# Eight-head graph attention with layer norm: P transposed on VectorE and through SBUF transfers instead of on TensorE

## What was changed

TensorE no longer transposes P. VectorE transposes `t_p` in 32x32 blocks into `blocks`; sixteen transfers inside SBUF per tile, of 64 KB each, move the blocks to their partitions in `p_turned`, eight issued by sync and eight by ScalarE; ScalarE makes the high part and GpSimd the low part, both reading runs of 32 columns. The values of a tile are computed three tiles behind its scores. K of a head (eight projections and the first Q) is projected in one burst ahead of the head's first tile, V (eight times two projections) in one ahead of its fourth, with K and V of one head in SBUF and five weight slots. All scores and projections share a ring of six PSUM banks; values have two banks. The mask is one transfer of 1 MB per tile, issued by ScalarE; `adj` passes through two chunk buffers in place of four, and after the first tile each mask tile is built during the scores of the tile before. All 128 tiles are unrolled. The normalisation at the end is all on VectorE, after the last tile's moments.

Cut to its core (`-` lines are left out but for the transposes):

```diff
-                def turn(g):
-                    for j in range(TPB):
-                        mm = nc.tensor.transpose(pt_bank[g % 2][:, j * P:(j + 1) * P],
-                                                 t_p[:, (TPB * g + j) * P:(TPB * g + j + 1) * P], ident[:])
-                    mm.then_inc(turned, 1)
+LAG = 3
+RING = 6
+SLOTS = 5
...
+                # sync
+                def load_w(upto):
...
+                        if n >= SLOTS:
+                            sp.wait_ge(projected, nth[w_keys[n - SLOTS]] + 1)
...
+                def load_adj(a):
...
+                    if a >= 2:
+                        sp.wait_ge(m_chunk, a - 1)
+                    sp.dma_start(adj_chunk[a % 2], adj_rows[t // 2, t % 2][:, q * BANK:(q + 1) * BANK]
+                                 ).then_inc(adj_loaded[a % 2], 16)
...
+                def shuffle(tau, i):
+                    if i == 0:
+                        sp.wait_ge(turned, tau + 1)
+                    if tau:
+                        sp.wait_ge(p_lo, 4 * (tau - 1) + i + 1)
+                    for j in range(QUADS // 2):
+                        sp.dma_start(p_turned[quad(j), i * BANK:(i + 1) * BANK],
+                                     blocks[tau % 2][quad(i), j * BANK:(j + 1) * BANK]).then_inc(shuffled[i], 16)
...
+                    for i in range(QUADS):
...
+                        if tau:
+                            shuffle(tau - 1, i)
+                        if h == 0 and t + 1 < TILES:
+                            load_adj((t + 1) * BANKS + i)
...
+                # TensorE
+                for tau in range(ALL + LAG):
+                    h, t = divmod(tau, TILES)
+                    if tau < ALL and t == 0:
...
+                        for c in range(C):
+                            project_x(("k", h, c))
+                        project_x(("q", h, 0))
+                    if tau < ALL and t == VALUES_FROM:
+                        pe.wait_ge(wout_lo, h + 1)
+                        for c in range(C + 1):
+                            if c < C:
+                                project_x(("vt", h, c))
+                            if c:
+                                wait_emptied(("vt", h, c - 1))
+                                project(("v", h, c - 1), vt_split[(c - 1) % 2], w_out)
+                    for g in range(BANKS):
+                        if tau < ALL:
+                            scores(tau, g)
+                            if g == 1 and t % 2 == 0 and t <= LAST_Q:
+                                project_x(("q", h, t // 2 + 1))
...
+                        if tau >= LAG:
+                            values(tau - LAG, g)
...
+                # GpSimd
+                def lo_p(tau, i):
+                    hi, lo = (by_chunk(p_split[tau % 2][:, part])[:, :, i, :] for part in (HI, LO))
+                    pool.wait_ge(p_hi, 4 * tau + i + 1)
+                    nc.gpsimd.tensor_tensor(lo, p_turned[:, i * BANK:(i + 1) * BANK].rearrange(
+                        "p (j b) -> p j b", b=QUAD), hi.bitcast(F32), ALU.subtract).then_inc(p_lo, 1)
...
+                # ScalarE
+                def hi_p(tau, i):
...
+                    act.wait_ge(shuffled[i], 64 * (tau + 1))
+                    nc.scalar.activation(by_chunk(p_split[tau % 2][:, HI])[:, :, i, :],
+                                         p_turned[:, i * BANK:(i + 1) * BANK].rearrange("p (j b) -> p j b", b=QUAD),
+                                         ACT.Copy).then_inc(p_hi, 1)
...
+                # VectorE
+                def turn(tau):
...
+                    dve.wait_ge(exp_done, tau + 1)
+                    nc.vector.transpose(blocks[tau % 2][:].rearrange("p (q j b) -> p j q b", q=QUADS, b=QUAD),
+                                        t_p[:].rearrange("p (j q b) -> p j q b", q=QUADS, b=QUAD)
+                                        ).then_inc(turned, 1)
...
+                for tau in range(ALL + LAG + 1):
+                    h, t = divmod(tau, TILES)
+                    if tau > LAG:
+                        add_y(tau - LAG - 1)
...
+                    elif 1 <= tau <= ALL:
+                        turn(tau - 1)
+                    for b in range(BANKS):
+                        if tau < ALL:
+                            score(tau, b)
+                            if b == 0 and tau:
+                                denominator(tau - 1)
...
+                            if b == BANKS - 1:
+                                row_max(tau)
+                            if tau + 1 < TILES and t != VALUES_FROM:
+                                build(t + 1, b)
```

More of the change, by code:

```diff
@@ L122, in graph_attention_layernorm @@
[L122 to L128, removed]
+        ln = sbuf("ln", [P, 144])
@@ new lines, in graph_attention_layernorm @@
+        bn = ln[:, 0:6]
+        mean_var = ln[:, 8:8 + 2 * TILES].rearrange("p (t s) -> p t s", s=2)
+        var_eps, std, rstd, newton, inv = (ln[:, 64 + i * TILES:64 + (i + 1) * TILES] for i in range(5))
+        y_bank = [ctx.enter_context(nc.psum_tensor(f"y_bank{i}", [P, BANK], F32)) for i in range(2)]
+        bank = [ctx.enter_context(nc.psum_tensor(f"bank{i}", [P, BANK], F32)) for i in range(RING)]
+        ident_filled, ident_ready = sem("ident_filled"), sem("ident_ready")
+        x_loaded = sem("x_loaded")
@@ L205, in lo_of @@
[L205 to L223, removed]
@@ new lines, in graph_attention_layernorm, with in_order @@
+        w_order = {}
+        def in_order(key):
+            give_home(key)
+            if key[0] in ("k", "q", "vt"):
+                w_order[key] = len(w_order)
+        VALUES_FROM = LAG
+        LAST_Q = 2 * (C - 2)
+        TURN_X = LAST_Q + 1
+        in_order(("x", 0))
+        for tau in range(ALL):
+            h, t = divmod(tau, TILES)
+            if t == 0:
+                for c in range(C):
+                    in_order(("k", h, c))
+                in_order(("q", h, 0))
+            if t == VALUES_FROM:
+                for c in range(C + 1):
+                    if c < C:
+                        in_order(("vt", h, c))
+                    if c:
+                        in_order(("v", h, c - 1))
+            for b in range(BANKS):
+                in_order(("s", tau, b))
+                if b == 1 and t % 2 == 0 and t <= LAST_Q:
+                    in_order(("q", h, t // 2 + 1))
+                if b == 1 and t == TURN_X and h + 1 < H:
+                    in_order(("x", h + 1))
@@ new lines, in _ @@
+                loaded = [0]
+                def load_w(upto):
+                    while loaded[0] < min(upto, len(w_keys)):
+                        n = loaded[0]
+                        loaded[0] = n + 1
+                        key = w_keys[n]
+                        if n >= SLOTS:
+                            sp.wait_ge(projected, nth[w_keys[n - SLOTS]] + 1)
+                        columns = src[key[0]].rearrange("(k p) n -> p k n", p=P)[:, :, key[2] * D:(key[2] + 1) * D]
+                        sp.dma_start(raw_slot[n % SLOTS][:], columns).then_inc(w_loaded[n % SLOTS], 16)
@@ new lines, in _, with store_out @@
+                assert loaded[0] == len(w_keys)
+                def store_out(first, stop):
+                    for f in range(HALVES):
+                        sp.dma_start(out_tokens[f][:, first:stop], y_tokens[:, f, first:stop]).then_inc(stored, 16)
+                sp.wait_ge(normed, 8)
+                store_out(0, 4)
+                sp.wait_ge(normed, TILES - 2)
+                store_out(4, C - 1)
+                for f in range(HALVES):
+                    sp.wait_ge(normed, TILES - 1 + f)
+                    sp.dma_start(out_tokens[f][:, C - 1], y_tokens[:, f, C - 1]).then_inc(stored, 16)
@@ new lines, in _, with own, wait_emptied, project @@
+                sp.wait_ge(stored, 16 * 3 * HALVES)
+            @block.tensor
+            def _(pe):
+                def own(key):
+                    r, fill = home[key]
+                    if fill > 1:
+                        pe.wait_ge(emptied[r], fill - 1)
+                    return bank[r]
+                def wait_emptied(key):
+                    r, fill = home[key]
+                    pe.wait_ge(emptied[r], fill)
+                def project(key, left, right):
+                    dst = own(key)
+                    for o in range(2):
+                        for i, (a, b, k) in enumerate(TERMS):
+                            mm = nc.tensor.matmul(dst[:, o * R:(o + 1) * R], left[:, a, k, o * P:(o + 1) * P],
+                                                  right[:, b, k, :], start=(i == 0), stop=(i == len(TERMS) - 1))
+                    mm.then_inc(projected, 1)
+                def project_x(key):
+                    pe.wait_ge(w_lo, w_order[key] + 1)
+                    project(key, w_of(key), x_t)
+                def turn_x(h):
+                    dst = own(("x", h))
+                    pe.wait_ge(x_loaded, 16 * (h + 1))
+                    for kc in range(KC):
+                        for f in range(HALVES):
```

(141 more changed lines are left out.)

913 lines of the change are left out of this document (295 added, 618 removed).

## What the kernel has to compute

```python
q = (x @ Wq).reshape(h, n, d)
k = (x @ Wk).reshape(h, n, d)
v = (x @ Wv).reshape(h, n, d)
a = jnp.einsum('hnd,hmd->hnm', q, k) * scale
a = a + spatial_encoding + edge_encoding      # both are adj
mask = spatial_encoding == 0.0
a = jnp.where(mask, -1000000.0, a)
a = jax.nn.softmax(a, axis=-1)
a = jnp.where(mask, 0.0, a)
out = jnp.einsum('hnm,hmd->hnd', a, v)
out = out.transpose(1, 0, 2).reshape(n, h * d)
return out @ Wout                             # then layernorm(x + this)
```

## Where the time went without the edit

| quantity | before |
|---|---|
| time, median of 3 runs | 2095.36 us |
| span of the profiled execution | 2092.3 us |
| TensorE busy | 2043.2 us (98%) |
| VectorE / ScalarE / GpSimd busy | 1159.7 / 843.0 / 264.9 us |
| DMA | 226.42 MB, queues 36.9% of the 16 engines' span |
| one scores bank through VectorE (L221, 128x512) | 680 ns, and 83 ns for its maximum |
| low part of a block out of PSUM on VectorE (L209, 128x512) | 691 ns |
| high part of it on ScalarE (L171, 128x512) | 597 ns |
| high part of a weight on ScalarE (L186, 128x512) | 623 to 625 ns |
| low part of a weight on GpSimd (L196, 128x512) | 1290 to 1296 ns |
| exponential of a tile on ScalarE (L176, 128x2048) | 2003 ns |
| zero mark of an `adj` chunk on VectorE (L243, 128x512) | 682 ns |
| the two additions to `y_acc` (L914, L917, 128x256) | 479 and 484 ns |
| one normalised tile at the end (L519, 128x256) | 440 ns |
| weight transfer of 256 KB, issue to landing | 3.7 to 4.1 us, 6.4 us at the start |
| `adj` chunk of 256 KB, issue to landing | 3.0 us |

### Its profile

One profiled execution on the slowest core, in us unless ns is written; L12 is line 12 of the kernel. 1 busy time (PEld: TensorE's weight loads), 2 busy tenths in 40 slices (PEclk: granted clock), 3 DMA queues, 4 the chain that ended last, 5 costly groups with the idle time before them and its releaser, 6 DMA issues.

```text
span 2092.3 us, 36481 instructions
## 1 busy us (share of the span) xinstructions
PE 2043.2 (98%) x12320; PEld 1789.0 (86%) x12320; DVE 1159.7 (55%) x2852; ACT 843.0 (40%) x1364; POOL 264.9 (13%) x207
## 2 busy tenths in 40 slices
PE   7899999999999999999999999999999999999997
PEld 7777788888888888888888888888888888888886
DVE  7788874454545445454555454455445445445555
ACT  4333333443443444334434434443344343343333
POOL 5111111101101101111011011011011111000000
PEclk9999999999999999999999999999999999999999
DMA  6766643333333333233333333333333332323332
GB/s 234 234 205 202 205 141 102 88 89 100 86 101 96 85 96 95 82 101 85 90 103 88 96 94 86 98 99 85 95 100 86 97 96 80 99 81 83 83 87 74
DMA packets 145607, 226.42 MB, mean 108 GB/s; under 512 B 12928, under 2 KB 70272, under 8 KB 143488
## 3 DMA queue, kind: packets, MB, share of 16 engines
q1 hardware_dynamic: 145536, 225.50, 36.9%
HBM read 206.57 MB, written 18.87 MB: 108 GB/s over the span
## 4 chain that ended last, share of the span: by engine, by line
PE 87%; DVE 5%; DMA 2%; issue 2%; ACT 0%; DVEq 0%; SPq 0%
PE bank L153 31%; PE bank L677 19%; PE bank L146 14%; PE bank L676 10%; PE bank L661 10%; DMA m_dram<-m_build 2%; DVE m_build L255 2%; PE bank L673 1%; PE bank L674 1%; DVE t_p L221 1%; DVE zero_mark L243 1%; DVE pt_l L209 0%; DVE k L209 0%; DVE y_acc L519 0%; DVE y_acc L914 0%
## 5 line engine op out<-in xcount | busy, mean ns | idle before, releaser
L153 PE MATMUL bank<-k,q_split 128*128 128x512 f32 x3072 | 840.8, 409 | 3.5 <-DVE k L209 2.5
L677 PE MATMUL bank<-v,pt_h 128*128 128x512 f32 x1856 | 673.5, 395 | 0.0
L153 PEld LDWEIGHTS bank<-k,q_split 128*128 128x128 f32 x3072 | 541.5, 190 | 95.7 <-issue 4.4
L209 DVE TENSOR_TENSOR pt_l<-bank,pt_h 128x512 fp32r<-128x512 f32 x496 | 342.7, 691 | 401.5 <-PE bank L153 392.5
L171 ACT ACTIVATE pt_h<-bank 128x512 fp32r<-128x512 f32 x496 | 296.2, 597 | 615.3 <-PE bank L661 615.2
L676 PE MATMUL bank<-v,pt_l 128*128 128x256 f32 x1856 | 522.5, 282 | 0.0
L677 PEld LDWEIGHTS bank<-v,pt_h 128*128 128x128 f32 x1856 | 348.9, 188 | 69.2
L676 PEld LDWEIGHTS bank<-v,pt_l 128*128 128x128 f32 x1856 | 350.5, 189 | 13.6
L221 DVE CUSTOM_DVE_ANT_0 t_p<-bank,m_sb 128x512 f32<-128x512 f32 x512 | 348.2, 680 | 1.8 <-PE bank L153 1.8
L176 ACT ACTIVATE t_p<-t_p,small 128x2048 f32<-128x2048 f32 x128 | 256.4, 2003 | 164.7 <-DVE small L229 157.5
L661 PE MATMUL bank<-ident,t_p 128*128 128x128 f32 x2048 | 307.6, 273 | 5.8 <-ACT t_p L176 3.7
(11 more groups left out here) (69 smaller groups left out, 1394.7 us busy)
## 6 DMA issues: line engine op xcount, KB each, us to landing
m_sb<-m_dram SPq DMA_DIRECT2D x508, 256.0 KB, 3.2
adj_chunk<-in_adj_dram SPq DMA_DIRECT2D x64, 256.0 KB, 3.0
raw_w_q<-in_L_gnn_Wq_dram SPq DMA_DIRECT2D x63, 256.0 KB, 3.7
raw_w_k<-in_L_gnn_Wk_dram SPq DMA_DIRECT2D x56, 256.0 KB, 3.9
raw_w_v<-in_L_gnn_Wv_dram SPq DMA_DIRECT2D x56, 256.0 KB, 4.1
m_dram<-m_build SPq DMA_DIRECT2D x14, 1024.0 KB, 5.0
raw_x<-in_x_dram SPq DMA_DIRECT2D x8, 256.0 KB, 4.4
place<-in_L_gnn_Wv_dram SPq DMA_DIRECT2D x8, 256.0 KB, 6.4
```

What stands on the lines that cost most here:

```text
L153: mm = nc.tensor.matmul(score_bank[b][:], q_split[:, a, k, f * P:(f + 1) * P], k_both[:, kk, k, b * BANK:(b + 1) * BANK], start=(i == 0), ...
L209: ins = nc.vector.tensor_tensor(dst, src, hi.bitcast(F32), ALU.subtract)
L677: mm = nc.tensor.matmul(*hi_v, start=False, stop=(g == BANKS - 1 and j == TPB - 1))
```

## On the chip

Change in run time: -3.8%.

| quantity | before | after |
|---|---|---|
| time, median | 2095.32 us (4 runs) | 2014.34 us (4 runs, 2012.92 to 2015.95) |
| span of the profiled execution | 2092.3 us | 2014.2 us |
| TensorE busy | 2043.2 us (98%) | 1854.8 us (92%) |
| VectorE / ScalarE / GpSimd busy | 1159.7 / 843.0 / 264.9 us | 1152.2 / 819.3 / 904.8 us |
| moved by DMA | 226.42 MB | 345.97 MB |

The ratio is 0.9619, 95% interval 0.9605 to 0.9632: 3.8% faster, 81 us. In the two profiled executions TensorE is busy 188.4 us less and idle 110.3 us more (159.4 against 49.1), which gives the 78.1 us between the spans.

A forecast was written before the change was run, and what follows sets the result against it. TensorE was taken to bound the kernel: 1850 us of its work plus idle time of 20 (start), 80 (first head), 30 (K bursts) and 20 (tail) gave 2000 us, range 1935 to 2080.

The forecast's parts named there:

- Which engine bounds it: Steady stretch: TensorE, busy 499.06 of 500 us, bounds the kernel; VectorE is busy half of it.
- What the transposes cost: TensorE, every tile: four transposes cost 0.35 us; removing them saves 1.4 us per tile, 180 us over 128 tiles.
- The start, 20 us: Kernel start: TensorE idles 20 us for x, the first weights and splits, with weights landing in 6.4 us.
- The first head, 80 us: First head: VectorE needs 15.4 us per tile against TensorE's 12, first chunk late; some 14 tiles lose 4 to 8 us each.
- The K bursts, 30 us: K projection bursts: slot turnround gives 1.5 to 1.6 us per projection, and GpSimd must fit in; 4 us lost per head.
- The tail, 20 us: Kernel end: the last tile's P arrives some 5 us late and normalisation is serial on VectorE; 20 us idle.
- The way to the other side: GpSimd's strided low part of P takes over 2.5 us, values wait every tile, about 2150 us; slower given 0.14.

## Looking back

### Why the prediction was right

Forecast were 2000 us, 1935 to 2080, and faster with a chance of 0.84; measured were 2014.34 us against 2095.32, ratio 0.9619 (0.9605 to 0.9632). The main cause of the measured outcome is that TensorE, which bounds the kernel, lost its transposes: with the same number of transposes put back on it, their results unused, the changed kernel took 2211.8 us in one run, 197 us more. The first 500 us, mostly the first head, gave back about half of the 230 us that this is worth over all eight heads, in idle time (114.8 us against 33.2 before) and at a lower clock (0.88 against 1.00). The larger share of that is VectorE's mask building and its late `adj` chunks, which pace the first head: with the mask operations cut to an eighth of their columns and two chunk loads of each tile moved ahead of the shuffles (the transfers that move P's blocks), the kernel took 1952.0 us, 62 us less.

**Which engine bounds it: right.** The step said that TensorE, busy 499 of 500 us in the steady stretch, is the bound, and VectorE at half is not. From 500 to 1900 us TensorE after is busy 1372.5 of 1400 us, and a head takes about 232 us in place of 255 (the distance between the starts of the bursts, and between the transposes of x).

**What the transposes cost: mis-sized.** The step took 0.35 us per four transposes from the distance of two starts, 180 us in all, and 1850 us of TensorE left. The matmuls behind also run faster once the transposes are gone: a bank of scores with a quarter of the values took 3.24 us (0.35, 1.48 and 1.41) and takes 2.79 (1.38 and 1.41), and with transposes put back the scores took 1.47 again. The price is 0.45 us for four, 0.11 for one, and 512 banks make 230 us. At full clock the rest is 8 x (64 x 1.38 + 64 x 1.41 + 32 x 1.44 + 0.35), about 1800 us. The same sum for the kernel before gives 2030, 13 less than the 2043.2 us that its profile calls busy; with these 13 the changed kernel has about 1813 us of work at the full clock, so this term was 37 us too high. The Trainium skill (TensorE: Matmul & The Clock Gate, Part 4: PE-mode transpose) gives about 275 ns for one transpose in a kernel's context, there for bfloat16; the mean duration of the float32 transposes before is 273 ns, which agrees. The price in a run of four is 0.11 us each.

**The start, 20 us: too high.** Up to the first scores, at 29.7 us, TensorE waited 3.8, 2.6, 1.1, 2.0, 0.5 and 1.5 us, 11.5 together.

**The first head, 80 us: too low, though its mechanism was right.** The step said VectorE would need 15.4 us per tile against 12 of TensorE, the tile's first chunk would come some 3 us late behind the shuffle, and 14 tiles would lose 4 to 8 us each. A plain tile took 19.0 us, 7 more than TensorE needs; in one near 218 us the first chunk was 3.4 us late. Each half was tried alone: two loads of each tile ahead of the shuffles gave 29 us and 16.5 us per tile, light mask operations 44 us and 15.6, and both together 62 us and 14.1. By the distance of the block transposes that begin two heads, the first head took 342.7 us and the later ones 231 to 233, 111 more; with both edits it took 276.2. Two things were left out. The opening of the head lost more than a plain tile: VectorE stood 10.9 us for an `adj` chunk at 50 us, where the DMA engines were full (share 1.04 from 50 to 60 us), and from 20 to 100 us TensorE was idle 37.8 us, 12.4 before; neither edit removed this wait (9.6 us with both). And the forecast priced all of TensorE's work at the full clock. The granted clock of the first 500 us was 0.88 where it had been 1.00, with 0.81 from 20 to 60 us and 0.63 from 60 to 100. Over the whole kernel TensorE was busy 1854.8 us on what takes 1813 at the full clock, so 42 us more, most of it here (from 500 to 1900 us the clock was 0.99). Beside the start, the first 500 us lost 103 us of idle time, 13.7 of it in the second head's K burst. The Trainium skill (TensorE: Matmul & The Clock Gate, Part 1: The HAM clock gate) says that the gate's default is the lower clock and that activity releases it. The trace agrees from 60 us on, with 0.63 in the stretch in which TensorE was busy 17.9 of 40 us and 1.00 from 400 to 500 us, where it was busy 99.7 of 100; the first 20 us, with 12.3 of them busy, show 1.00, so the lower clock at the very start is not seen.

**The K bursts, 30 us: right in size, with half of the cause missed.** From 500 to 1900 us, with six bursts, TensorE is idle 27.5 us: 13.7 ahead of a head's first scores, where ScalarE's queue held Q's high part behind a weight that had not landed, and 11.9 for GpSimd's low parts of weights. The second head's burst, before 500 us, lost another 13.7. The forecast had named the slots' turnround and GpSimd, and not ScalarE's order. Its own sum for the turnround, 3.9 + 0.6 + 1.3 + 1.4 us over five slots, is 1.44 us per projection and not 1.5 to 1.6, which is what TensorE needs for one, so from that sum no loss followed. With ScalarE's order changed the kernel took 2001.8 us, 12.5 us less.

**The tail, 20 us: right in size.** From 1900 us to the end TensorE is idle 16.8 us.

**The way to the other side: did not come.** It needed GpSimd's low part of P to take over 2.5 us. It took 1.30 us, in runs of 32 columns, against 1.29 for a contiguous weight before. In the first head TensorE did wait for it, 42.0 us in all, but because it came late and not because it was slow: with both edits of the first head the wait was 7.5 us, at the same 1.30. The Trainium skill (GPSIMD Engine Reference, Specifications) says that GpSimd's SBUF interfaces are shared with VectorE, and that instructions of VectorE with two SBUF inputs are among those that contend for them. The trace shows no slowdown between the two kernels, with VectorE busy 55% of the middle stretch. The block transpose, put at 2.3 us, took 2.309.

That the total came within 14 us is luck. The forecast had 37 us too much work at the full clock, 9 too much for the start, and 3 each for the bursts and the tail; against that it had nothing for the clock, which took 42 us, and 80 for the idle time beside the start in the first 500 us, which was 103. These errors nearly cancel.

### What to carry to other kernels

Price an instruction on the bounding engine by what the period of the whole group loses, and not by the distance to the next start alone: the neighbours behind it also run faster once it is gone. When the bounding engine gets lighter, look for the stage whose second engine was already nearly full (here VectorE was 89% busy in the first head); the gain of that stage is gone (with the transposes put back the first head took 346.0 us, without them 342.7), and its idle time also costs the clock. A load that the slow engine needs must not stand in a queue behind a transfer that waits for that same engine: two loads per tile moved ahead gave 29 us.

### What the runs showed of the hardware

- A 32x32 block transpose of 128x2048 float32 on VectorE takes 2.309 us, 1.13 ns per column with strided reading and writing, where a bank of scores through VectorE takes 687 ns for 512 columns, 1.34 ns each.
- The sixteen 64 KB transfers inside SBUF took 2.0 to 2.1 us each from issue to landing, but held their queues: ScalarE's queue shows 5.30 us for eight of them in a tile, 0.66 us each, where one 256 KB `adj` load on sync's queue takes 0.33 us alone and 0.57 to 0.61 between shuffles. ScalarE, 41% busy, had the time here.
- One gap of 2.28 us ahead of a head's first scores was followed by a bank of scores at 2.25 us in place of 1.38 (granted clock 0.62 from 604 to 608 us). With ScalarE's order changed and the gap at 1.46 us the clock at that place stayed at 1.00, its full level. The length of one gap does not decide it: in that run a gap of 2.50 us stood 8 us earlier, and the 24 matmuls behind it took 3.13 us, as they do at the full clock (3.14).
